# Two feed-forwards: VectorE's row work and Pool's last bias additions change places at three joints

### What does this kernel compute?

```python
x = x + scan_layer(layernorm(x))            # A: gated linear scan over the tokens
x = x + ffn(layernorm(x))                   # B: first feed-forward
x = x + attention(layernorm(x))             # C: higher-order linear attention, 16 heads of 64
x = x + ffn(layernorm(x))                   # D: second feed-forward, the same weights

def ffn(x):                                 # W1 (1024, 256), W2 (256, 1024), made ternary
    h = gelu(x @ ternary(W1).T + b1)
    return h @ ternary(W2).T + b2
```

### What does the change do?

In the first feed-forward's very first task the statistics, the normalising and the turn of the next block stand at steps 4, 6 and 7 instead of 1, 3 and 4. At the joint of the attention with the second feed-forward the turn of batch 0's block 1 goes ahead of the last addition of the attention's output; in the second task the normalising and turn stand at steps 6 and 7 instead of 4 and 5, and the copies of a landed block move from step 6 to 5 in the second task and from step 4 to 5 in the third. Pool's additions of b2 to block 3 wait until the low part of that block's rows is written, where they waited for the normalising.

```diff
@@ first feed-forward, VectorE
-                            if f == 1:
+                            if f == (4 if first and b == 0 else 1):
...
                                 ln.dve_statistics(dve, b, 0 if last else i + 1, n0 + i + 1)
-                            if f == 3:
+                            if f == (6 if first and b == 0 else 3):
                                 dve.wait_ge(ln.rstd_done[b], START + n0 + i + 2)
                                 ln.dve_normalise(dve, b, 0 if last else i + 1, n0 + i + 1, ln_rstd)
-                            if f == 4:
+                            if f == (7 if first and b == 0 else 4):
                                 dve.wait_ge(ln.normalised[b], START + (n0 + i + 2) * CH)
                                 ln.dve_turn(dve, b, turned, moves(b, i))
@@ second feed-forward
             def high_at(t):
-                return 6 if t == 1 else 4
+                return 5 if t < 3 else 4
@@ second feed-forward, Pool
-                        pool.wait_ge(ln.normalised[b], START + (nd + min(i + 2, NBLK)) * CH)
+                        if i + 1 < NBLK:
+                            pool.wait_ge(ln.normalised[b], START + (nd + i + 2) * CH)
+                        else:
+                            pool.wait_ge(ln.low_done[b], START + (nd + NBLK) * DC)
@@ second feed-forward, VectorE
                 normalise_for(0, 1)
-                add_out(CHUNKS - 1)
                 dve.wait_ge(krow_done, 2 * CHUNKS)
                 turn_for(0, 1, k32)
+                add_out(CHUNKS - 1)
                 ln.dve_statistics(dve, 1, 1, nd + 1)
...
-                        if f == (4 if t == 1 else 3) and i + 1 < NBLK:
+                        if f == (6 if t == 1 else 3) and i + 1 < NBLK:
                             normalise_for(b, i + 1)
-                        if f == (5 if t == 1 else 4) and i + 1 < NBLK:
+                        if f == (7 if t == 1 else 4) and i + 1 < NBLK:
                             turn_for(b, i + 1, k32)
                         if target and f == high_at(t) + (t > 1):
                             ln.dve_low_rows(dve, target[0], nd + target[1])
```

### What does the profiler show before the change?

The page is one execution under the profiler, slowest core; times in us unless marked ns, Lnnn a source line. Parts: engine busy times, 40 slices in busy tenths (PEclk is TensorE's granted clock), DMA queues, the critical chain, the costliest instruction groups (busy, mean ns, idle before and its releaser), DMA issues.

```text
span 1018.0 us, 41711 instructions
## 1 busy us (share of the span) xinstructions
PE 986.6 (97%) x18990; PEld 892.7 (88%) x18990; DVE 619.3 (61%) x1312; ACT 490.4 (48%) x941; POOL 105.6 (10%) x130
## 2 busy tenths in 40 slices
PE   8999899999999999999999999999999999989988
PEld 7888799998899988998999889989999887879977
DVE  6888877763456536545555465554654666568763
ACT  5676776643343444432443344334343444546753
POOL 2461221220000000000000000000000000022220
PEclk9999999999999999999999999999999999999999
DMA  9432212233323424433333333332342345232321
GB/s 318 142 74 83 80 47 83 83 125 126 107 91 126 145 86 139 136 107 106 128 127 107 127 127 106 125 130 85 128 148 86 127 149 167 65 104 83 104 74 52
DMA packets 76576, 115.82 MB, mean 114 GB/s; under 512 B 8816, under 2 KB 63472, under 8 KB 75376
## 3 DMA queue, kind: packets, MB, share of 16 engines
q1 hardware_dynamic: 76128, 113.15, 33.6%
q10 hardware_dynamic: 272, 0.00, 0.0%
HBM read 60.17 MB, written 52.95 MB: 111 GB/s over the span
## 4 chain that ended last, share of the span: by engine, by line
PE 91%; DVE 4%; DMA 2%; issue 1%; ACT 1%; SPq 1%; POOL 0%; POOLq 0%; DVEq 0%; ACTq 0%
PE bank L256 7%; PE bank L257 6%; PE bank L258 6%; PE bank L1254 6%; PE bank L1280 6%; PE bank L1265 5%; PE bank L1244 3%; PE bank L1314 3%; PE bank L1291 3%; PE bank L1302 3%; PE bank L855 3%; PE bank L857 3%; PE bank L1246 3%; PE bank L1245 3%; PE bank L1316 3%; PE bank L1315 3%
## 5 line engine op out<-in xcount | busy, mean ns | idle before, releaser
L1515 ACT COPY qt<-bank 128x512 f32<-128x512 f32 x64 | 37.6, 587 | 153.2 <-PE bank L258 153.2
L1655 DVE STREAM_TRANSPOSE k<-kt 128x512 f32<-128x512 f32 x64 | 43.4, 697 | 105.2 <-ACT kt L1510 55.6
L1676 DVE TENSOR_TENSOR state_s<-bank,state_s 128x256 f32<-128x256 f32 x124 | 46.8, 420 | 72.5 <-ACT ut L1528 70.5
L1510 ACT COPY kt<-bank 128x512 f32<-128x512 f32 x64 | 37.6, 587 | 109.7 <-PE bank L258 109.7
L1314 PE MATMUL bank<-wo_hi,ot_hi 128*128 128x256 f32 x256 | 74.9, 293 | 2.1 <-issue 1.5
L256 PE MATMUL bank<-ln_xhi,wq_hi 128*128 128x256 f32 x256 | 75.5, 295 | 0.3 <-issue 0.3
L256 PE MATMUL bank<-ln_xhi,wk_hi 128*128 128x256 f32 x256 | 75.1, 293 | 0.0
L257 PE MATMUL bank<-ln_xlo,wk_hi 128*128 128x256 f32 x256 | 72.0, 281 | 0.9 <-issue 0.9
L257 PE MATMUL bank<-ln_xlo,wq_hi 128*128 128x256 f32 x256 | 72.3, 283 | 0.0
L258 PE MATMUL bank<-ln_xhi,wq_lo 128*128 128x256 f32 x256 | 72.3, 282 | 0.0
L258 PE MATMUL bank<-ln_xhi,wk_lo 128*128 128x256 f32 x256 | 71.7, 280 | 0.0
(11 more groups left out here) (169 smaller groups left out, 2843.5 us busy)
## 6 DMA issues: line engine op xcount, KB each, us to landing
k_rows_scratch<-k SPq DMA_DIRECT2D x32, 512.0 KB, 2.9
k<-k_rows_scratch SPq DMA_DIRECT2D x128, 128.0 KB, 2.9
u_rows_scratch<-sc_and_k SPq DMA_DIRECT2D x31, 512.0 KB, 3.4
landed<-u_rows_scratch SPq DMA_DIRECT2D x124, 128.0 KB, 3.0
ln_xn<-x_rows_scratch SPq DMA_DIRECT2D x88, 128.0 KB, 2.9
x_rows_scratch<-B_turned SPq DMA_DIRECT2D x8, 512.0 KB, 2.6
x_rows_scratch<-C_turned SPq DMA_DIRECT2D x8, 512.0 KB, 4.4
out_dram<-xres SPq DMA_DIRECT2D x16, 256.0 KB, 3.0
```

### What were the times without the change?

| | before |
|---|---|
| time, median of 3 runs | 1020.37 us (1017.95 to 1020.54) |
| profiled execution | 1019.7 us, span 1018.0 us |
| TensorE busy | 986.6 us (97%) |
| TensorE weight load busy | 892.7 us (88%) |
| VectorE busy | 619.3 us (61%) |
| ScalarE busy | 490.4 us (48%) |
| Pool busy | 105.6 us (10%) |
| chain that ended last | PE 91%, DVE 4%, DMA 2%, issue 1%, ACT 1% |

### Faster or slower?

The edit hardly moved the run time (-0.46%).

| | before | after |
|---|---|---|
| time, median | 1018.56 us (5 runs, 1017.95 to 1020.54) | 1014.11 us (5 runs, 1013.16 to 1016.59) |
| profiled execution, span | 1018.0 us | 1011.4 us |
| TensorE busy | 986.6 us | 984.8 us |
| ratio after to before | | 0.9954, 95% interval 0.9938 to 0.9969 |

The change makes the kernel 0.46% faster by the ratio, some 4.7 us; gains and losses of whole kernels are taken from the ratio throughout. The three runs of before shown at first had a median of 1020.37 us; two more came in beside the runs of after. The two profiled executions lie 6.6 us apart, more than the medians, so not all of what follows recurs in each execution.

The account below looks back on a forecast made before the run. TensorE, busy 97% of the span, was taken as the bound. Gains of 4.7 us at the last joint and 1.2 at the attention's, less 0.6 at the first, gave 5.3 us, so 1015.1 us, range 1011.5 to 1018.5.

Parts of the forecast that it names:

- the last joint: End of second feed-forward: with Pool's last two additions held, the low-part subtractions take 1.3 us instead of 5.61; 4.7 us gained.
- The attention's joint with the second feed-forward: Turn starts 1.8 us earlier, TensorE's 4.3 us wait shrinks to about 2.3, a new 0.7 us wait opens; 1.2 us gained.
- The first joint: First feed-forward: 0.9 us of short waits goes, rows land later, TensorE waits about 1.5 us; 0.6 us net lost.
- The strongest way to the other side: Late turns at first two joints open waits, 3 + 1.5 us each, ending at 1024 us; within 0.3%: 0.20, slower: 0.08.

### Why was the prediction right, and where its terms were mis-sized?

The prediction was 1015.1 us, a gain of 5.3 us, in a range of 1011.5 to 1018.5; measured were 1014.11 us and a ratio of 0.9954 (0.9938 to 0.9969), a gain of 4.7 us. The direction and the sum held. Two of the three terms behind the sum did not, and their errors cancelled in part, so that the sum came out this close was in part luck. The 1015.1 us were also counted from the first median of 1020.37 us; from that of five runs, 1018.56 us, the same gain gives 1013.3.

**The main cause: Pool's last two additions of b2 no longer stand on the two low-part subtractions at the last joint.** These subtractions make `ln_xlo` of block 3 of batch 0, for which TensorE waited at 974 us. Predicted: 4.7 us, made of a 3.0 us wait of TensorE, 0.15 us of start and 1.5 us at the lower clock. With Pool's new wait made alone the kernel was 4.0 us faster (ratio 0.9961, 0.9947 to 0.9976); between the traces of before and of the full change the stretch gave 4.85 us. The 1.5 us of clock are not lost in every execution: with only the attention's joint changed the same wait of 2.98 us stood there and the clock stayed at 1.00. The two subtractions went from 5.61 to 1.27 us. Why they had been slow is shown by cutting Pool's two additions of 128x1024 into eight of 128x256 and leaving them in place: Pool was busy for as long as the subtractions ran, and yet these took 2.36 us, 1.23 us at most each, and the kernel was 0.51% faster. So a subtraction that reads two operands from SBUF stood still for the one Pool instruction under way, 2.4 us with the long form; one that reads a PSUM bank and SBUF took 0.65 us beside the same additions. The Trainium skill states it in "SBUF — State Buffer", section "Who interferes with whom": a VectorE instruction with two SBUF inputs contends with a GpSimd instruction that reads SBUF, and whichever starts first holds the port pair for its whole instruction. By that rule, the traces agree: 2.87 us for the longest subtraction beside 2.4 us additions, 1.23 us beside the short ones, 0.69 us beside none.

**The attention's joint with the second feed-forward.** Predicted: the turn goes ahead of the last output addition, TensorE's wait of 4.3 us shrinks to 2.3, a new wait of 0.7 us opens one task later, 1.2 us gained with the clock included. Measured: waits of 1.46 and 1.24 us, and a gain of 2.6 us in the trace; with this order made alone the kernel took 0.27% less (ratio 0.9973, 0.9957 to 0.9989), 2.8 us. The mechanism was right, the delayed rows of the other batch included; the size was low by half. Three sizes were off. The first wait shrank by 2.9 us and not by 2.0: the turn started 1.8 us earlier, as forecast (895.09 instead of 895.93 us, in a trace that was 0.93 us late at that point), but from its end to ScalarE's copy the rows also took only 7.1 us, where they had taken 8.2. All four kernels with the earlier turn have 7.1 and all four without it 8.2 to 8.3; why is not shown. The sum gave next to nothing for the clock, though the prediction says that this wait costs clock too: it was granted at 0.57 from 910 to 914 us before and at 1.00 after, and the first six pairs of products behind the wait started within 2.40 us instead of 3.99, 1.6 us less. Against this the new wait was 1.24 us and not 0.7.

**The first joint.** Predicted: with VectorE's row work three steps later, 0.9 us of short waits go, the rows land later, ScalarE holds two steps for them, a new wait of 1.5 us comes, a loss of 0.6 us net. Measured: short waits from 2.8 to 2.1 us, a new wait of 2.1, and 3.5 us lost in the trace by 138 us into the span, 1.8 of them before the next block's first product and 1.7 behind it, where the clock was granted at 0.57 for 4 us. With this part made alone the kernel was 1.9 us slower (ratio 1.0019, 1.0003 to 1.0035), and the change without it was 8.4 us faster than before, against 4.7 with it. So the sign was right and the term was three to six times too small. Two things were missed. The rows needed 7.4 us from the end of the turn to the copy and not 6.6, and the new wait was 2.1 us. And the sum counted no lower clock behind it. In the trace of the full change that is half of the loss; with this part alone the wait was 1.9 us, the clock stayed at 1.00, and 1.7 us were lost by 138 us.

The new wait goes back to one step in ScalarE's order. With the full change and ScalarE's copy of the landed rows moved behind one more gelu, the rows landed no earlier, and the 2.1 us wait was gone from the trace. What that gives in time is not settled: the ratio to before was 0.9929 (0.9904 to 0.9954), which overlaps both the full change's and the 0.9918 (0.9903 to 0.9933) of the change without this part, so the first joint's edit is not shown to gain anything even then.

**What no term had.** In the rest of the first feed-forward and in the attention the kernel after made up 2.2 us of its lateness. No part of the change acts there. Between the additions at 223 and 905 us, kernels without any edit in between drifted against before by -1.5 us (Pool's additions in pieces), -1.2 (first joint's edit alone) and +0.6 (Pool's wait alone, with a stretch at the lower clock in the attention); with the attention's joint changed alone it was -1.6 up to 890 us. A good part of those 2.2 us is thus a difference between executions; whether the attention, whose last steps wait on transfers, takes up some of a delay is left open and was not tried.

The strongest way to the other side was that both late turns open waits as long as those removed and both bring the lower clock. Both opened a wait, of 2.1 and 1.24 us, and only the first was followed by the lower clock.

### What carries over to other kernels?

When Pool has work that nobody waits for yet, place its instructions where VectorE reads no two operands from SBUF, or cut them short: here the price was set by the length of one Pool instruction. Cutting costs Pool time, 6.5 us for eight pieces where two whole additions take 4.8. When rows are normalised later in a task, look at every consumer of the landed rows on each engine that works in order, and move it back if it would hold work that is ready; here one step on ScalarE removed a wait of 2.1 us. At the first joint TensorE's short waits shrank by 0.7 us, and 1.9 to 3.7 us were lost a block later.

### What did the runs show of the hardware?

How TensorE's clock answers to a wait differed from one execution to the next. Behind the waits of 4.3 to 4.5 us at the attention's joint it fell in all four traces that have one. Behind the 2.98 us wait at the last joint it was 0.62 over 4 us in the trace of before, and 1.00 in that of the attention's joint alone. Behind 2.08 us it fell to 0.57 over the next 4 us. Behind 1.9 us and the shorter waits at the joints it stayed at 1.00, but in the trace of Pool's wait alone it fell to 0.57, from 271 to 275 us, behind a gap of 1.71 us in TensorE's records in the attention, where other traces have such gaps of up to 1.9 us without a fall. So these traces give no length of wait below which the clock is safe. Where it fell, single products came 0.43 us apart instead of 0.23, so TensorE ran at the lower of its two levels, 1.2 GHz, for most of those 4 us, which cost 1.5 to 1.7 us. Two executions of one program can differ by that much, 0.15% of this kernel. The Trainium skill, "TensorE: Matmul & The Clock Gate", Part 1, says that the activity monitor runs free of the kernel and that the same kernel meets it at another phase in each run. The traces agree as far as they go: equal waits were answered differently. They do not show the phase.

Three Pool additions back to back did not shut VectorE out altogether: with 2.4 us additions each of the two subtractions got in behind one of them (they take 2.68 and 2.83 us in the chain of work of the kernel before), and with pieces of 0.85 us on average likewise (2.36 us for both).
